# Graph layers in a row: edges sorted inside each tile, and a segment maximum taken by a running maximum

### What does this kernel compute?

```python
x = ln(x + relu(segment_sum((x @ weight[r])[src, edge_type_20] * edge_weight, dst)))   # "rel"
x = ln(x + relu(x @ W + segment_sum((x @ M)[src], dst)))                               # "conv"
# attention: 4 heads of 64, relation edge_type_8
score = sum(q_att[etype, dst] * k[src], -1) * (pri[etype] / 8)     # 50,000 x 4
m     = segment_max(score, dst)                                    # 3125 x 4
ex    = exp(score - m[dst])
alpha = ex / segment_sum(ex, dst)[dst]
x = ln(x + sigmoid(skip) * (segment_sum(alpha * v_msg[etype, src], dst) @ a_linears))
for l in (0, 1):                                                   # "gcn0", "gcn1"
    h = relu(segment_sum(norm * (h @ W[l])[src], dst) + b[l] + h @ resW + resb)
x = ln(x + h)
```

### Which lines change?

In the "rel" stage, tiles 0 to 219, and in the "conv" stage, tiles 220 to 390, one tile per item is ranked by destination: TensorE spreads the tile's keys over all partitions, VectorE compares and counts, VectorE makes a permutation matrix of the ranks, and TensorE multiplies it with the tile's row indices and destinations. Near the end of the "conv" stage the sorted destinations are brought into the layout of the items and stored, which was done at its start before with the unsorted ones. The score stage gathers in the sorted order. It takes its scores in batches of 16 items: TensorE transposes them, VectorE runs one scan (the running maximum, begun anew at each new destination) over 128 edges for the batch, and keeps the value at the last edge of each destination; these are transposed back and brought to the destination's row by one-hot matmuls, whose one-hots ScalarE makes. The mask, the transposes and the reduction per item go away. The loop of the score stage has 262 turns in place of 223. The sum stage of the attention reads the sorted destinations, and a block that clears semaphores is put between the two attention stages. The diff, cut to its core:

```diff
         def _(act):
             act.wait_ge(blank, 2)
             act.wait_ge(back, 16)
-            for k, field in enumerate((F_ROW20, F_SRC, F_ROW8)):
+            for k, field in enumerate((F_ROW20, F_SRC)):
                 nc.scalar.activation(m.rows_i[:, k, :], m.rec[:, :, field], ACT.Copy)
 
...
     def vector(self, dve):
         m, nc = self.m, self.nc
+        nc.vector.tensor_scalar(m.tile_key[:, :], m.rec[:, :, F_DST], float(P), m.rowid[:, :], ALU.mult, ALU.add)
+        nc.vector.memset(m.dst_s[:, USED:TILES], NO_DST)
         dve.wait_ge(self.placed, 1)
...
+class TileSort:
+
...
+    def tensor(self, pe, i):
+        m = self.m
+        if i < self.count:
+            t = self.first + i
+            if i >= 2:
+                pe.wait_ge(self.ranked, i - 1)
+            pe.matmul(bank(m, 4 + i % 2, 0, P), m.tile_key[:, t:t + 1].to_broadcast([P, P]), m.ident[:, :],
+                      start=True, stop=True).then_inc(self.spread, 1)
+        k = i - 2
+        if 0 <= k < self.count:
+            pe.wait_ge(self.permed, k + 1)
+            pe.matmul(bank(m, 6, 2 * k, 2 * k + 2), self.perm[:, k % 4, :], m.rec[:, self.first + k, F_ROW8:F_DST + 1],
+                      start=True, stop=True).then_inc(self.settled, 1)
+
+    def vector(self, dve, i):
+        m, nc = self.m, self.nc
+        if i < self.count:
+            t = self.first + i
+            dve.wait_ge(self.spread, i + 1)
+            if i >= 4:
+                dve.wait_ge(self.permed, i - 3)
+            if i >= 2:
+                dve.wait_ge(self.ranked, i - 1)
+            nc.vector.tensor_scalar(self.junk[:, i % 2, :], bank(m, 4 + i % 2, 0, P), m.tile_key[:, t:t + 1], 0.0,
+                                    ALU.is_lt, ALU.add, accum_out=self.rank[:, i % 4:i % 4 + 1]).then_inc(self.ranked, 1)
+        k = i - 1
+        if 0 <= k < self.count:
+            dve.wait_ge(self.ranked, k + 1)
+            if k >= 4:
+                dve.wait_ge(self.settled, k - 3)
+            nc.vector.tensor_scalar(self.perm[:, k % 4, :], m.cols[:, :], self.rank[:, k % 4:k % 4 + 1], None,
+                                    ALU.is_equal).then_inc(self.permed, 1)
+
+    def scalar(self, act):
+        m, nc = self.m, self.nc
+        lo, hi = self.first, self.first + self.count
+        both = bank(m, 6, 0, 2 * self.count).rearrange("p (k f) -> p k f", f=2)
+        act.wait_ge(self.settled, self.count)
+        nc.scalar.activation(m.rows_i[:, ROWS8, lo:hi], both[:, :, 0], ACT.Copy).then_inc(self.kept, 1)
+        nc.scalar.activation(m.dst_s[:, lo:hi], both[:, :, 1], ACT.Copy).then_inc(self.kept, 1)
+
...
+class SortedColumns:
 
...
+    TURN, FIND, MOVE, TURN_BACK, REPEAT = 180, 184, 187, 190, 190
...
+    def tensor(self, pe, i):
+        m = self.m
+        if i == self.TURN:
+            pe.wait_ge(self.sorter.kept, 2)
+            for b, n in ItemColumns.PARTS:
+                mm = pe.transpose(m.ps[0:n, 4, b * P:(b + 1) * P], m.dst_s[:, b * P:b * P + n], m.ident[:, :])
+            mm.then_inc(self.turned, 1)
+        if i == self.FIND:
+            pe.wait_ge(self.copied, 2)
+            for b, n in ItemColumns.PARTS:
+                mm = pe.matmul(bank(m, 5, 0, 2 * ITEMS), self.flat[0:n, b, :], m.pick[0:n, b, :],
+                               start=(b == 0), stop=(b == len(ItemColumns.PARTS) - 1))
+            mm.then_inc(self.found, 1)
+        if i == self.TURN_BACK:
+            pe.wait_ge(self.moved, 1)
+            n = self.PART
+            for b in range(4):
+                mm = pe.transpose(m.ps[0:n, 7, b * P:(b + 1) * P], m.near_s[:, b * n:(b + 1) * n], m.ident[:, :])
+            mm.then_inc(self.rows_turned, 1)
+
+    def vector(self, dve, i):
+        m, nc = self.m, self.nc
+        if i == self.MOVE:
+            dve.wait_ge(self.found, 1)
+            nc.vector.tensor_tensor(m.near_s[:, :], bank(m, 5, 0, 2 * ITEMS), m.low[:, :], ALU.subtract).then_inc(self.moved, 1)
+        if i == self.REPEAT:
+            dve.wait_ge(self.moved, 1)
+            nc.vector.tensor_copy(m.near_rep[:, :].rearrange("p (c h) -> p c h", h=HEADS),
+                                  m.near_s[:, :].rearrange("p (c o) -> p c o", o=1).to_broadcast([P, 2 * ITEMS, HEADS]))
+
...
-def aggregate_edges(nc, m, stage, table, rows, weighted=False, count=False, first=False, second=False):
+
+def aggregate_edges(nc, m, stage, table, rows, weighted=False, count=False, first=False, sorts=None):
...
-        before = ItemColumns(ctx, nc, m) if first else ItemRows(ctx, nc, m) if second else None
+        before = ItemColumns(ctx, nc, m) if first else None
+        sorter = TileSort(ctx, nc, m, stage, *sorts) if sorts else None
+        columns = SortedColumns(ctx, nc, m, sorter) if sorts and not first else None
...
+            if sorter:
+                sorter.scalar(act)
+            if columns:
+                columns.scalar(act)
...
             for i in range(ITEMS):
...
                                    start=(j == 0), stop=(j == 1))
                 mm.then_inc(multiplied, 1)
                 regs.load(i + 1)
+                if sorter:
+                    sorter.tensor(pe, i)
+                if columns:
+                    columns.tensor(pe, i)
+            if sorter:
+                for i in range(ITEMS, ITEMS + 2):
+                    sorter.tensor(pe, i)
             regs.free()
...
                     onehots(i)
                 regs.load(i + 1)
+                if sorter:
+                    sorter.vector(dve, i)
+                if columns:
+                    columns.vector(dve, i)
                 if i >= 1:
                     add(i - 1)
...
 def attention_scores(nc, m):
 
+
+    BATCH = 16
+    BEST = (7, 4)
+    batches = [range(lo, min(lo + BATCH, ITEMS)) for lo in range(0, ITEMS, BATCH)]
...
+        near_at = {items[0] + 8: b for b, items in enumerate(batches)}
+        turn_at = {items[-1] + 2: b for b, items in enumerate(batches)}
+        back_at = {items[-1] + 4: b for b, items in enumerate(batches)}
+        lag = BATCH + 7
+        done_at = {items[-1] + lag + 1: b for b, items in enumerate(batches)}
+        total = ITEMS + lag + BATCH + 3
...
         def _(pe):
             regs = ItemRegisters(pe, m, "score")
...
-                regs.load(i + 1)
-                if i >= 1:
-                    b = (i - 1) % 2
-                    pe.wait_ge(masked_ready, i)
-                    pe.wait_ge(reduced, i)
+                    regs.load(i + 1)
+                if i in near_at:
+                    b = near_at[i]
+                    c, n = 2 * batches[b][0], 2 * len(batches[b])
+                    if b >= 1:
+                        pe.wait_ge(run_ready, b)
+                    pe.transpose(m.ps[0:n * HEADS, 5, 0:P], m.near_rep[:, c * HEADS:(c + n) * HEADS],
+                                 m.ident[:, :]).then_inc(near_turned, 1)
+                if i in turn_at:
+                    b = turn_at[i]
+                    items = batches[b]
+                    pe.wait_ge(scored, items[-1] + 1)
+                    pe.wait_ge(near_copied, b + 1)
+                    pe.transpose(m.ps[0:2 * HEADS * len(items), 5, 0:P],
+                                 m.scores[:, items[0]:items[-1] + 1, :].rearrange("p i f -> p (i f)"),
+                                 m.ident[:, :]).then_inc(score_turned, 1)
+                if i in back_at:
+                    b = back_at[i]
+                    n = 2 * HEADS * len(batches[b])
+                    pe.wait_ge(top_ready, b + 1)
+                    if b >= 1:
+                        pe.wait_ge(topx_ready, b + 1)
+                    pe.transpose(bank(m, 6, 0, n), tops[0:n, b % 2, :], m.ident[0:n, 0:n]).then_inc(top_turned, 1)
+                k = i - lag
+                if 0 <= k < ITEMS:
+                    b = k // BATCH
+                    if k % BATCH == 0:
+                        pe.wait_ge(topx_ready, b + 2)
+                        if b >= 2:
+                            pe.wait_ge(best_ready, 2 * (b - 1))
+                    pe.wait_ge(onehot_ready, k + 1)
                     for j in (0, 1):
-                        for h in range(HEADS):
-                            mm = pe.transpose(bank(m, 4 + 2 * b + j, h * P, (h + 1) * P), masked[:, b, j, h, :], m.ident[:, :])
-                    mm.then_inc(masked_turned, 1)
+                        c = 2 * (k % BATCH) + j
+                        o = c * (HEADS + 1)
+                        mm = pe.matmul(bank(m, BEST[b % 2], o, o + HEADS + 1), m.onehot[:, 2 * (k % UNROLL) + j, :],
+                                       topx[:, b % 2, c, :], start=True, stop=True)
+                    mm.then_inc(best_spread, 1)
             regs.free()
...
-            for i in range(ITEMS):
+            for i in range(total):
...
-                b = i % 2
-                act.wait_ge(scored, i + 1)
-                act.wait_ge(masked_turned, i + 1)
-                for j in (0, 1):
-                    for h in range(HEADS):
```

(247 more changed lines are left out.)

6 lines of the change are left out of this document (1 added, 5 removed).

### Where does the old version spend its time?

The page is one execution under the profiler, slowest core; times in us unless marked ns, Lnnn a source line. Parts: engine busy times, 40 slices in busy tenths (PEclk is TensorE's granted clock), DMA queues, the critical chain, the costliest instruction groups (busy, mean ns, idle before and its releaser), DMA issues. The chain is left out here.

```text
span 4813.5 us, 65718 instructions
## 1 busy us (share of the span) xinstructions
PE 3327.5 (69%) x11424; PEld 2109.3 (44%) x11424; DVE 2367.3 (49%) x6824; ACT 1164.5 (24%) x3533; POOL 2616.2 (54%) x2745
## 2 busy tenths in 40 slices
PE   7999366765666649995555556888876666666663
PEld 3444144443444424444444445777634444344442
DVE  8100044444333343227999997767663333433335
ACT  2333100001000002226777776555411000010000
POOL 3777677770777700006445443777503777437774
PEclk9999677778677779999999998777788777787776
DMA  4333233331333332334333333555402333223332
GB/s 145 149 144 148 71 105 105 105 105 35 106 105 105 105 96 122 137 125 145 106 107 108 105 108 93 162 162 162 113 11 73 105 105 105 73 74 106 105 105 85
DMA packets 209567, 521.17 MB, mean 108 GB/s; under 512 B 64932, under 2 KB 92998, under 8 KB 196230
## 3 DMA queue, kind: packets, MB, share of 16 engines
q0 software_dynamic: 125120, 309.27, 22.5%
q1 hardware_dynamic: 52002, 150.90, 8.1%
q10 hardware_dynamic: 32164, 57.91, 4.0%
HBM read 385.05 MB, written 132.82 MB: 108 GB/s over the span
## 5 line engine op out<-in xcount | busy, mean ns | idle before, releaser
L468 POOL DMA_INDIRECT gcn_edges_g<-table,rows_i x782 | 741.9, 949 | 567.8 <-ACTq L602 330.0
L671 DVE TENSOR_TENSOR acc<-acc,ps 128x256 f32 (+1 forms) x880 | 371.5, 422 | 1180.7 <-PE ps L635 1173.9
L635 PE MATMUL ps<-gcn_edges_g,gcn_edges_onehot 128*128 x1760 | 669.4, 526 | 324.6 <-SPq L479 301.5
L468 POOL DMA_INDIRECT score_g<-table8k,rows_i x391 | 371.1, 949 | 821.9 <-POOLq L1107 487.0
L635 PEld LDWEIGHTS ps<-gcn_edges_g,gcn_edges_onehot 128*128 128x128 f32 x1760 | 415.1, 257 | 578.9 <-issue 520.6
L745 ACT ACTIVATE masked<-off,scores 128x128 f32<-128x128 bf16 x1760 | 537.8, 388 | 234.3 <-DVE scores L780 234.3
L468 POOL DMA_INDIRECT conv_edges_g<-table,rows_i x391 | 371.3, 950 | 237.2 <-POOLq L979 118.3
L194 POOL DMA_INDIRECT records<-rec,slots x391 | 377.1, 964 | 194.4 <-issue 125.0
L468 POOL DMA_INDIRECT sum_g<-table8v,rows_i x391 | 379.6, 971 | 182.9 <-issue 107.9
L728 PE MATMUL ps<-ident,masked 128*128 128x128 f32 x1760 | 242.2, 281 | 327.8 <-ACT masked L745 327.8
L246 PE MATMUL ps<-w,xt 128*128 128x512 f32 x1000 | 437.9, 597 | 20.0 <-ACT xt L214 20.0
(11 more groups left out here) (203 smaller groups left out, 4090.4 us busy)
## 6 DMA issues: line engine op xcount, KB each, us to landing
table<-tb SPq DMA_DIRECT2D x50, 1280.0 KB, 4.5
score_dst_bc<-dst_rows ACTq DMA_DIRECT2D x110, 256.0 KB, 3.3
sum_dst_bc<-dst_rows ACTq DMA_DIRECT2D x110, 256.0 KB, 3.4
table8k<-tb SPq DMA_DIRECT2D x25, 1024.0 KB, 3.9
table8v<-tb SPq DMA_DIRECT2D x25, 1024.0 KB, 4.5
gcn_edges_g<-table,rows_i POOLq DMA_INDIRECT x782
table<-gcn_tb SPq DMA_DIRECT2D x50, 128.0 KB, 1.7
records<-rec,slots POOLq DMA_INDIRECT x391
```

The costliest lines, as they stand in the source:

```text
L468: pool.indirect_dma_start(out=m.g[:, 2 * (p % RING) + j, 0:D], out_offset=None, in_=table, in_offset=bass.IndirectOffsetOnAxis(ap=m.rows_i ...
L635: mm = pe.matmul(bank(m, k, 0, width), m.onehot[:, 2 * k + j, :], window(m.g, slot + j, 0, width), start=(j == 0), stop=(j == 1))
L671: nc.vector.tensor_tensor(acc, acc, bank(m, i % UNROLL, 0, width), ALU.add).then_inc(added, 1)
```

### How fast was the old version?

| what | value |
|---|---|
| time, median of 3 runs | 4814.88 us (4811.91 to 4815.56) |
| the profiled execution, its span | 4816.47 us, 4813.5 us |
| TensorE matmul busy | 3327.5 us (69%) |
| VectorE busy | 2367.3 us (49%) |
| ScalarE busy | 1164.5 us (24%) |
| GpSimd busy | 2616.2 us (54%) |
| mean rate of the DMA engines | 108 GB/s |

### What did the forecast say?

Gathers would bound the score stage, a VectorE-TensorE circle rel and conv: 4815 - 235 (score) + 245 (rel) + 160 (conv) + 5 (clears), about 4990, a little off for full rings: 4970 us, 8 in 10 between 4850 and 5090.

### Faster or slower?

Slower: a run takes 10.3% more time than it did.

The kernel takes 5309.77 us (median of 8 runs, 5307.59 to 5313.1) for 4814.94 us before (8 runs): 1.1028 times as long, 95% interval 1.1016 to 1.104. That is slower by 495 us, where 155 us were forecast.

A forecast was written before the change was run, and what follows sets the result against it.

The forecast's parts named there:

- The score stage gains 235 us: Score stage: without reduction and mask VectorE needs about 2 us an item, so gathers set the pace; 235 us gained.
- 30 and 5 were forecast: Score stage's end: a tail of about 30 us for the last batches; block of clears: about 5 us.
- The sort turns the overlapped work into a circle: Rel and conv: VectorE waits for the spread behind item i's matmul before item i+1's one-hots; 245 and 160 us lost.
- The circle takes 3.3 us an item: Rel and conv: one-hots, matmul, spread, count, permutation, add and handovers in sequence, estimated at 3.3 us an item.
- Four matmul records take 1.13 us; if none overlapped they would take 2 us and a turn 3.7; 3.35 is taken: Rel and conv, matmul term: 1.13 us, or some 2 us without overlap; turn possibly 3.7 us, 3.35 taken for rel.
- a forecast of 245: Rel: 220 sorted items take 737 us in place of 490, so 245 us lost.
- 160: Conv: 171 items at 3.25 us and 49 at some 1.9 take 650 us for 490, 160 lost.
- the 20 us that had been taken off: Sort stages: a little taken off about 4990 us, giving 4970, because slower stages start with a full ring.
- The way to the other side: Rel and conv: spread hides behind the data wait, about 20 us lost each, 4620 us; faster by over 0.2%: chance 0.09.

### Why was the prediction right in direction and short in size?

The main cause of the measured outcome: in the two sum stages VectorE's count of item i waits for a spread that TensorE issues behind the matmul of item i, and VectorE makes the one-hots of item i+1 only after it. The two engines, which had worked one item apart, now take turns, 4.17 us an item for the 2.2 us of the gathers, and in this alternation TensorE's granted clock falls from 0.75 to 0.50. With the same operations and the spread put ahead of the matmul the kernel took 4573.5 us in place of 5309.8, 4.9% less than the kernel before (4806.7 us beside that run); that shows the circle. With the circle kept and matmuls added that nobody needs, the granted clock rose to 1.00 and the kernel took 4898.2 us; that shows the clock's part.

- *The score stage gains 235 us.* Right. From its first gather to that of the next stage it went from 770 us to 533, 237 less. The gathers set its pace (490 us for 705), and VectorE's busy time fell from 718 us to 411. A tail of 43 us follows the last gather, with the block of clears in it; 30 and 5 were forecast. That the gain fits to 2 us is partly luck: 490 and 30 us left after a gain of 235 imply 755 us before, and the stage was 15 us longer than that before the change and 13 us longer than 520 after it.
- *The sort turns the overlapped work into a circle.* Right, and in the order that was forecast: matmul, spread, count, permutation, add, one-hots. A change of the kernel before that adds no operation and only makes VectorE wait for the matmul of its own item lost 522 us (5328.9 for 4806.7).
- *The circle takes 3.3 us an item.* Right within 0.2 us at the higher clock: with extra matmuls in TensorE's wait, which brought the granted clock to 1.00, a turn took 3.10 us.
- *Four matmul records take 1.13 us; if none overlapped they would take 2 us and a turn 3.7; 3.35 is taken.* This is the step that failed, by the size of one term. The forecast names no granted clock: it took the matmul from one turn of the kernel before, at 1.13 us, in a stage where the gathers set the pace and the mean granted clock was 0.75, half-way between the two levels. In the circle the clock stood at 0.50: the four matmul records took 2.07 us, not 1.13, the spread 0.63, not 0.3, and a turn 4.17 us. The sum has a slip here too: 2 us in place of 1.13 makes 4.2 us a turn and not 3.7. That this is so near the measured 4.17 is luck, since the reason given for it did not hold: the records still overlapped (673 ns each in the mean, four of them in 2.07 us), and at a granted clock of 1.00 the same four took 1.13 us again. Rel lost 447 us for a forecast of 245, conv 284 for 160. The two misses, 202 and 124 us, are nearly all of the 340 us that the forecast lacked; the rest is the 20 us that had been taken off because a slower stage starts with a full ring of gathered rows, less 5 for the clears, which lie in the tail above, and 2 in the score stage.
- *The way to the other side, a spread hidden behind the data wait, 4620 us.* It did not come about, since in this order TensorE cannot issue the spread before the matmul that waits for its one-hots; moved ahead of it, the spread did hide, and the time was 4573.5 us.

How the loss of 495 us divides: with the added matmuls, at the higher clock, rel took 690 us from first to last matmul for 917, and conv 595 for 773, so the lower clock costs some 405 us in the two (the whole kernel 412: 4898.2 for 5309.8). The circle at the higher clock costs 220 us in rel (690 for 470) and 106 in conv (595 for 489), and the score stage gives 237 back. The Trainium skill, page "TensorE: Matmul & The Clock Gate", Part 1, says that "the default state is throttled, and activity releases the throttle"; the trace agrees, 0.50 with waits of 1.45 us in every turn and 1.00 once added matmuls had cut them to 0.78. The same page, Part 2 (on what each phase is for), says that matmuls stay in program order on TensorE and only weight loads are pulled ahead; here too the trace agrees: the spread started 1.86 us after the matmul's start, though its keys had been ready since the stage began.

### What carries over to other kernels?

When side work is hung into a pipelined loop, look on each engine at what stands ahead of it in program order: work that needs nothing of the current item should be issued ahead of the wait for that item, or the engine that takes its result loses its lead of one item. Price a new circle between two engines at TensorE's lower clock, since a TensorE that waits in every turn may be granted no more; here that was 4.17 us for 3.10. A helper's busy time says little of its price: without the sort's operations in the two stages the kernel took 4568.2 us, with them ahead of the matmul 4573.5, with them behind it 5309.8, so the same sort cost about 5 us in one place, no more than executions of one kernel differ by, and some 740 us in the other.

### What did the runs show of the hardware that was not expected?

Six more matmul records for each sorted item, whose result nobody reads, made the kernel 412 us faster, as the granted clock of the two stages went from 0.50 and 0.55 to 1.00 and 0.99. And the records' busy time did not tell where the clock would be: the score stage of before had 0.99 with TensorE busy for 434 of 764 us, rel with the sort had 0.50 with 597 of 919. Part of that is the clock's own doing, as the same records are longer at the lower level (2.07 us for 1.13); but rel with the spread put ahead of the matmul had 0.90 with 381 of 471, a larger share than the score stage's at a lower clock. Nor did the length of one wait tell it: the kernel before waited 1.32 us ahead of the matmul of 1.13 us in the turn that was read from its rel stage, where the mean was 0.75, and with the sort 1.45 us at 0.50. What in the alternation takes the clock down was not separated further.
